# Two-layer transformer on one core: who writes layer 1's rounded features, where the first stacks are issued, and when the last weights are converted

**Profile.** The page is one execution under the profiler, slowest core; times in us unless marked ns, Lnnn a source line. Parts: engine busy times, 40 slices in busy tenths (PEclk is TensorE's granted clock), DMA queues, the critical chain, the costliest instruction groups (busy, mean ns, idle before and its releaser), DMA issues. The chain is left out here.

```text
span 1619.7 us, 23847 instructions
## 1 busy us (share of the span) xinstructions
PE 1349.3 (83%) x9154; PEld 1009.7 (62%) x9154; DVE 1119.8 (69%) x1042; ACT 720.3 (44%) x1483; POOL 256.3 (16%) x294
## 2 busy tenths in 40 slices
PE   5726579898988989898989669898989898999886
PEld 1214467676766767676777357767676767677665
DVE  4619999999999999999964545454554545454422
ACT  2156476756556565755442233333424242424141
POOL 0000010101010010100031112424232323232112
PEclk9757899999999999999999779999999999999897
DMA  9441101211212111211212724161515151515110
GB/s 376 157 148 48 81 25 57 95 53 65 85 65 85 65 33 54 95 53 52 99 65 82 160 94 99 54 136 55 130 50 141 47 130 53 131 40 129 26 41 20
DMA packets 61882, 140.73 MB, mean 87 GB/s; under 512 B 14400, under 2 KB 32192, under 8 KB 53632
## 3 DMA queue, kind: packets, MB, share of 16 engines
q1 hardware_dynamic: 61824, 139.94, 28.2%
HBM read 113.69 MB, written 25.69 MB: 86 GB/s over the span
## 5 line engine op out<-in xcount | busy, mean ns | idle before, releaser
L962 DVE TENSOR_TENSOR_SCAN l_early<-l_early 128x2048 f32<-128x2048 f32 x64 | 282.7, 4418 | 10.3 <-ACT l_early L805 9.4
L1018 PE MATMUL pv<-l_early,fr_ident 128*128 128x256 f32 x1024 | 244.2, 394 | 34.0 <-DVE l_early L971 34.0
L1018 PEld LDWEIGHTS pv<-l_early,fr_ident 128*128 128x128 f32 x1024 | 200.6, 198 | 79.8 <-DVE l_early L971 39.2
L1034 PE MATMUL gu<-l_h2h,w 128*128 128x256 f32 (+1 forms) x704 | 196.8, 315 | 41.8 <-DVE l_hh L988 23.3
L805 ACT ACTIVATE l_early<-l_early,l_A 128x255 f32<-128x255 f32 x512 | 210.6, 500 | 36.3 <-DVE l_early L948 34.4
L1034 PE MATMUL gu<-l_h2l,w 128*128 128x256 f32 (+1 forms) x704 | 181.3, 293 | 0.0
L1034 PEld LDWEIGHTS gu<-l_h2h,w 128*128 128x128 f32 (+1 forms) x704 | 139.5, 198 | 56.4 <-DVE l_hh L988 27.8
L1044 PE MATMUL op<-w,l_hh 128*128 128x512 f32 (+1 forms) x352 | 167.1, 603 | 8.5 <-DVE l_hh L988 8.5
L1436 DVE TENSOR_REDUCE l_nm<-l_bank 128x6 f32<-128x768 f32 x128 | 117.9, 952 | 68.7 <-PE l_bank L1530 67.8
L971 DVE TENSOR_TENSOR l_early<-l_early,shared 128x2048 f32<-128x2048 f32 x64 | 146.0, 2282 | 0.0
L934 DVE TENSOR_TENSOR l_early<-l_early,shared 128x2048 f32<-128x2048 f32 x64 | 145.3, 2271 | 0.0
(11 more groups left out here) (186 smaller groups left out, 2679.2 us busy)
## 6 DMA issues: line engine op xcount, KB each, us to landing
shared<-s_bc SPq DMA_DIRECT2D x32, 1024.0 KB, 6.5
fr_late<-s_qk SPq DMA_DIRECT2D x192, 128.0 KB, 4.2
shared<-in_wmod SPq DMA_DIRECT2D x4, 2048.0 KB, 12.8
raw<-in_w SPq DMA_DIRECT2D x8, 1024.0 KB, 12.8
s_qk<-shared SPq DMA_DIRECT2D x32, 256.0 KB, 2.2
s_qk<-fr_rpl SPq DMA_DIRECT2D x32, 256.0 KB, 2.4
shared<-in_w SPq DMA_DIRECT2D x14, 512.0 KB, 4.3
shared<-s_rows SPq DMA_DIRECT2D x24, 256.0 KB, 4.2
```

The costliest lines, as they stand in the source:

```text
L962: dve.tensor_tensor_scan(ws, dA[:, i % DR].rearrange("p n t -> p (n t)"), ws, 0.0, ALU.mult, ALU.add).then_inc(scanned.sem, 1)
L1018: ins = pe.matmul(ys[:, k], ident[:], w[:, s, n], start=False, stop=(h == HALF - 1 and k % 2 == 1 and n == NH - 1), skip_group_check=True)
L1034: ins = pe.matmul(gu[0:r, s, g, :], wk, hk, start=(k == 0 and part_ is h2h), stop=last)
```

**Old kernel.**

| what | before |
|---|---|
| median of 3 runs | 1621.76 us (1620.78 to 1624.51) |
| profiled execution, own time / span | 1621.44 us / 1619.7 us |
| TensorE (PE) busy | 1349.3 us, 83% |
| VectorE (DVE) busy | 1119.8 us, 69% |
| ScalarE (ACT) busy | 720.3 us, 44% |
| GpSimd (POOL) busy | 256.3 us, 16% |
| mean granted TensorE clock | 0.921 |
| from 860 to 960 us: PE / DVE / ACT busy | 73.7 / 51.8 / 24.8 us |
| from 1060 to 1160 us: PE / DVE / ACT busy | 92.3 / 52.9 / 35.5 us |

**Computes.**

```python
h = _layernorm(x) * (1 + ca) + sa
q, k, v = (proj(w) for w in (wq, wk, wv))      # [B, heads, T, 16]
q, k = _apply_rope(q, sin, cos), _apply_rope(k, sin, cos)
scores = jnp.einsum('bnth,bnsh->bnts', q, k) * (1.0 / math.sqrt(h))
attn = jax.nn.softmax(jnp.where(causal, scores, -jnp.inf), axis=-1)
x = x + ga * (jnp.einsum('bnts,bnsh->bnth', attn, v) @ wo.T)
h = _layernorm(x) * (1 + cb) + sb
x1, x2 = jnp.split(h @ w12.T + b12, 2, axis=-1)
x = x + gb * ((_silu(x1) * x2) @ w3.T + b3)
```

**Patch.** Three edits. First, a helper `features` has ACT compute each 128x256 block twice from PSUM, once into `hf` and once into the rounded high part, for both norms of layer 1; POOL computes the remainder alone, and its semaphore counts one step per block instead of two. Second, in the closing part of layer 0 only `stack 0` is left, and layer 1's SyncE program issues the 12 transfers of the second half before it waits for the x2 store. Third, the conversions of chunks 10 to 13 move from the first pass to the first four steps of the second pass; in batch 0 the load of the residual and its rows moves from step 0 to step 4, and TensorE waits for all chunks ahead of the last `values` instead of ahead of `maxima`.

```diff
+def features(act, fr, high, col, shift, scale, ready):
+    for k in range(KT):
+        for out_ in (fr.hf, high):
+            ins = act.activation(out_[:, k], fr.tpT[:, k], ACT.Identity, bias=col[:, shift * KT + k:shift * KT + k + 1],
+                                 scale=col[:, scale * KT + k:scale * KT + k + 1])
+        ins.then_inc(ready.sem, 1)
-def high_and_low(pool, fr, high, low_, need, ready, b):
+def remainder(pool, fr, high, low_, need, ready, b):
     for k in range(KT):
         wait(pool, need, b, k + 1)
-        pool.tensor_tensor(high[:, k], fr.hf[:, k], fr.one[:].broadcast_to([P, T]), ALU.mult).then_inc(ready.sem, 1)
-        wait(pool, ready, b, 2 * k + 1)
         pool.tensor_tensor(low_[:, k], fr.hf[:, k], high[:, k].bitcast(F32), ALU.subtract).then_inc(ready.sem, 1)
...
-        close = [("stack 0", "stack 1"), (), ("norm1 1",)]
+        close = [("stack 0",), (), ("norm1 1",)]
...
-            weights(10)
...
-            weights(11)
...
-            weights(12)
...
-            weights(13)
...
             for u in range(UN):
                 part("weigh", b, u)
+                if u < 4:
+                    weights(10 + u)
                 if u == 0:
                     do("down", p)
                     do("out", p)
+                if u == (4 if isinstance(b, int) and b == 0 else 0):
                     part("load", b, 0)
...
         def _(sp):
+            front_sync(sp, scr, front, "stack", 0, 1)
             sp.wait_ge(front.x2_out.sem, front.x2_out.at(NB - 1, 16))
...
-                    modulated(colB, SB, CB, h2f_ready)
+                    features(act, front, h2h, colB, SB, CB, h2f_ready)
...
-                    elif step == "maxima":
+                    elif step == "values" and i == UN - 1:
                         pe.wait_ge(w1_low.sem, W1N)
```

More of the change, by code:

```diff
@@ L148, in __init__ @@
         self.xn_ready, self.lnT_ps = S("xn_ready", 1), S("lnT_ps", 1)
-        self.hf_ready, self.h_ready = S("hf_ready", KT), S("h_ready", 2 * KT)
+        self.hf_ready, self.h_ready = S("hf_ready", KT), S("h_ready", KT)
         self.qk_ps, self.raw_ready = S("qk_ps", 2 * KT), S("raw_ready", KT)
@@ L212, in front_gpsimd @@
     elif step == "features":
-        high_and_low(pool, fr, fr.hh, fr.hl, fr.hf_ready, fr.h_ready, b)
+        remainder(pool, fr, fr.hh, fr.hl, fr.hf_ready, fr.h_ready, b)
     elif step == "sin":
@@ L230, in front_scalar @@
         before(act, fr.v_ps, b, TT)
-        for k in range(KT):
-            act.activation(fr.hf[:, k], fr.tpT[:, k], ACT.Identity, bias=fr.colA[:, SA * KT + k:SA * KT + k + 1],
-                           scale=fr.colA[:, CA * KT + k:CA * KT + k + 1]).then_inc(fr.hf_ready.sem, 1)
+        features(act, fr, fr.hh, fr.colA, SA, CA, fr.hf_ready)
     elif step == "qk" and i % 2 == 1:
@@ L320, in front_tensor @@
             if i == 0:
-                wait(pe, fr.h_ready, b, 2 * k + 2)
+                wait(pe, fr.h_ready, b, k + 1)
             c, a = 2 * w + k // 2, k % 2 * D + m * P
@@ L1175, in layer1 @@
         o_ps, x1_ready, x1b_ready = S("o_ps", 1), S("x1_ready", 1), S("x1b_ready", 1)
-        h2f_ready, h2_ready = S("h2f_ready", KT), S("h2_ready", 2 * KT)
+        h2f_ready, h2_ready = S("h2f_ready", KT), S("h2_ready", KT)
         g_ps, sg_ready, fh_ready = S("g_ps", KT), S("sg_ready", KT), S("fh_ready", KT)
@@ L1334, in part @@
                 elif step == "h2":
-                    high_and_low(pool, front, h2h, h2l, h2f_ready, h2_ready, b)
+                    remainder(pool, front, h2h, h2l, h2f_ready, h2_ready, b)
                 elif step == "weights" and i == W1A - 1:
@@ L1358, in _ @@
         def _(act):
[L1359 to L1363, removed]
             def inner_high(b, i):
@@ L1407, in part @@
                         last_ = isinstance(b, int) and b == NB - 2
-                        wait(act, h_ready, b + (1 if last_ else 2), 2 * KT)
-                    modulated(colB, SB, CB, h2f_ready)
+                        wait(act, h_ready, b + (1 if last_ else 2), KT)
+                    features(act, front, h2h, colB, SB, CB, h2f_ready)
                 elif step == "inner":
@@ L1636, in part @@
                             if i == 0 and g == 0:
-                                wait(pe, h2_ready, b, 2 * k + 2)
+                                wait(pe, h2_ready, b, k + 1)
                             a = w12col(k) + g * D + i * P
```

**Effect.** New time over old: 0.9831, so faster.

| what | before | after |
|---|---|---|
| median | 1621.27 us of 4 | 1595.95 us of 4 (1594.01 to 1597.18) |
| ratio, with 95% interval | | 0.9831 [0.9807, 0.9855] |
| profiled execution, own time / span | 1621.44 / 1619.7 us | 1594.01 / 1592.2 us |
| mean granted TensorE clock | 0.921 | 0.931 |

What follows compares the result with a forecast made beforehand. The prediction took TensorE as the bound in layer 1, and SyncE's 24 stack transfers and the x2 store as ending last between the layers. Its terms, 6 + 13 + 1.3 = 20 us, gave 1602 us, range 1594 to 1612.

Steps and rivals of the forecast that it cites:

- The layer boundary: Between layers 0 and 1: with twelve stack transfers left before the x2 store, engines are released near 899.7 instead of 906.1; 6 us.
- The steady batches: Layer 1's six steady batches: GpSimd's cosine product comes 2.3 us earlier, TensorE's 1.95 us wait goes; 6 x 2.2 = 13 us.
- The first batch: Layer 1's batch 0: moved conversions take about 4 us from the first pass and add about 4 to the second; net zero.
- The tail: After the last batch: the same chain as in steady batches, with nothing to overlap, gives about 1.3 us.
- The way to the other side: Second pass stalls 8 us, rotated keys come 3 us a batch later, cancelling all gains; near 1627 us; slower has chance 0.04.

**Why the prediction was right in its direction and short in its size.**

The measured gain is 25.3 us, 1621.27 to 1595.95 us; the forecast was 20 us, to 1602 us, with 1594 to 1612 as its range. The main cause of the outcome is one half of one edit: in the second norm of layer 1, ScalarE instead of GpSimd writes the rounded features. With that alone the kernel took 0.9878 [0.9857, 0.9900] of its old time, 20 us less; with the same step of the first norm alone it took 1.0008 [0.9988, 1.0027].

- **The layer boundary, forecast 6 us.** The forecast counted SyncE's transfers ahead of the x2 store: 24 of them took 17.44 us, twelve take 8.4, and from then on VectorE's last sum holds the store. The engines are released 6.5 us earlier (a further 1.1 us of that execution's lead had arisen in layer 0). With the stacks' edit alone layer 1 began 6.6 us earlier, and the first batch and the steady batches kept their lengths; the kernel took 0.9947 [0.9931, 0.9962] of its time, which is 6 to 11 us. This step was right.
- **The steady batches, forecast 6 x 2.2 = 13 us: the step that failed.** The forecast was that GpSimd, with four of its eight operations gone, reaches its cosine product 2.3 us sooner, and that TensorE's wait on VectorE's maxima goes. That mechanism was right: VectorE waited 4.63 us for the product and now 1.19, and TensorE's wait of 1.95 us is gone. The term was mis-sized, because a wait was priced as idle time alone, and what it does to the matmuls behind it was put at nothing. Before, the granted clock fell from 2.4 to 1.2 GHz after two waits of 1.95 and 1.33 us, and in the trace 24 matmuls then started 0.213 us apart instead of 0.118: 24 x 0.095 = 2.3 us. In the changed kernel the second wait still takes 1.32 us, but three of the six batches show no fall and went from 85.3 to 81.05 us, 4.3 us less. Two fall for some 14 to 16 matmuls and take 82.4 and 82.5 us. The last had a clock of 0.98 before and has it after, and gained the wait alone, from 83.7 to 81.9 us. Together this is 20.3 us instead of 13. TensorE's busy time in the six batches, with the same matmuls, fell from 469.6 to 460.7 us, so by estimate 9 of the 20.3 us are the clock and 11 the waits. That it is the clock was shown by filling the 1.95 us of the old kernel with sixteen matmuls whose results nobody reads: the scores had to wait for VectorE just as long, but three of the five batches of 85.3 us went to between 82.9 and 83.1 us, with a clock of 1.00 instead of 0.96; the other two went to 84.4 at 0.98, and the sixth from 83.7 to 82.5 us.
- **The first batch, forecast net zero from 4 us less and 4 us more.** In the traces the batch became 2.6 us longer: its first pass fell from 54.2 to 49.4 us, its second rose from 24.5 to 31.9. Three errors lie in this step. The first is the sum: three conversions of 1.23 us with 0.82 us of wait each are 6.2 us and not 4, and four conversions moved. What waits behind them on other engines and the clock (0.78 in the shorter pass, 0.74 in the longer) were not counted; with the conversions alone put back, the first pass of the changed kernel took 57.0 us, 7.6 more. The second is the later pass, which went to 24.6 us with them put back, 7.4 less. The forecast moved the first reciprocal by 4.7 us, but the statistics of batch 2 (1.28 us and their sequel) also stand between the fourth of them, that of chunk 13, and the reciprocal in program order, and the reciprocal moved by 6.4 us relative to the start of the pass. ScalarE then idled 4.93 us and TensorE 4.33 us, and the clock fell to 1.2 GHz behind it. The third is the first norm, whose doubled activations on ScalarE the forecast put at nothing in this batch: with the conversions in their old place they made the first pass 2.9 us longer (57.0 against 54.1 us). In the whole time none of this can be seen: the changed kernel took 0.9831 of the old time, and 0.9830 with the conversions put back, each known to about 4 us. That the two terms of the conversions cancel was luck: both were about half of what they are. Without the new features they did not quite cancel, with 5.4 us less in one pass and 8.0 us more in the other.
- **The tail, forecast 1.3 us.** It became 2.4 us shorter, and all of that lies between TensorE's transposes of the last second norm and the sum with the residual, 12.2 us before and 9.8 after. The feed-forward matmuls start 2.00 us after the transposes instead of 2.24; the other 2.15 us come behind, where before the matmuls of each of the four blocks waited for a product and a remainder of GpSimd and began 1.3 to 1.4 us after those of the one ahead; now it is 0.8 to 0.9 us. How much of it is the clock (0.76 in the old tail, 0.81 in the new) was not isolated. The sizes are rough: the five kernels in which GpSimd writes the second norm's features had tails of 48.8 to 50.8 us, the three in which ScalarE does 46.3 to 48.0.
- **The way to the other side.** It was that the late conversions would stall the second pass by 8 us and that ScalarE's longer step would delay the rotated keys by 3 us a batch. The first came true almost to the number (7.4 us), but was paid for in the first pass. The second did not lengthen a batch. ScalarE's eight activations ended at 1093.35 us of the new trace; VectorE waited 1.92 us for the rotated part that ScalarE rounds next, but would have waited for GpSimd's product in that time anyway, and did so for another 1.19 us.

The forecast of 20 us is 1.2% of the kernel's time and the measured gain 1.7%. A chance of 0.92 on faster fits that sum only if every shortening counts as faster.

What stays open: which batches still see the clock fall. In the changed kernel batches with the same instructions took 81.05 us at a clock of 1.00 or 82.4 us at 0.98, and no run here isolates what decides it. Nor does any run isolate the conversion of chunk 13 from the three that moved with it.

**What to carry to other kernels.**

A wait of TensorE can be worth more than its own length. Look at the rows behind it: where matmuls of the same shape start 0.21 us apart instead of 0.12, the wait's removal may also give back the slow matmuls. Here 1.95 us of waiting carried 2.3 us more in three of six batches, and part of it in two. And when work is moved to a stretch where an engine is idle on average, read the program order of every engine it passes through: a conversion put ahead of the statistics and a reciprocal stands in the trace before stalls of ScalarE and TensorE of over 4 us each, though VectorE had been busy for only 8.1 of the 24.5 us of that pass before.

**What the runs showed of the hardware that was not expected.**

- Two waits of 1.95 and 1.33 us, with 1.7 us of matmuls between them, were followed by matmuls at 1.2 GHz in every steady batch before, 24 of them in the batch read here; the second wait alone, in the kernel after, was followed by a full clock in three of six batches and by a shorter fall in the other three (clock 0.77 from 1182 to 1188 us).
- Adding 112 matmuls in one of TensorE's waits, sixteen in each of seven batches, made the kernel 0.5% faster (0.9947 [0.9927, 0.9966]).
- ScalarE writes the second, rounded copy of a 128x256 block from PSUM at the same price as the first: one activation every 0.45 us, against 0.61 us for GpSimd's product and a GpSimd remainder of 0.73 us that could not start before it.
